# Splitting the q and k projections into bf16 parts: a minus-identity matmul and three ScalarE copies in place of three Pool passes

## The chip, the cores and the metric

One core of a Trainium2 chip runs one program, once. The metric is the device time of one execution in microseconds. Engines: PE (TensorE, matrix multiply), DVE (VectorE), ACT (ScalarE), POOL (GpSimd) and SP (SyncE, which here issues all DMAs). Each engine takes its instructions in order, and they wait for one another through semaphores.

## The reference, cut to what matters

For each of 8 batches of 512 tokens with 256 channels (x) and 128 context channels (ctx):

```
n   = layernorm(x)
q,k,v   = n @ Wq + bq,  n @ Wk + bk,  n @ Wv + bv          # 16 heads of 16
qc,kc,vc= n @ Wcq + bcq, ctx @ Wck + bck, ctx @ Wcv + bcv
y   = softmax(causal(q k^T / 4)) v + softmax(qc kc^T / 4) vc
x1  = x + tanh(g_xattn) * (y @ Wp + bp)
out = x1 + tanh(g_ffn) * bitffn(layernorm(x1))   # quantised, 1024 hidden, 3-tap convolution, silu
```

All in float32. The kernel multiplies q by k in bf16, so it carries each of q, k, qc and kc as three bf16 parts whose sum is the float32 value: high = bf16(a), mid = bf16(a - high), low = bf16(a - high - mid). The parts are stacked along the contraction axis (6 blocks of 16 rows), so one matmul of 96 rows sums the six products of parts that matter.

## The kernel before, in words

A batch is an iteration of 128 units: 4 groups of 4 heads, 8 steps (4 key tiles of self-attention, 4 of the context), 4 heads. A unit is one head's score tile: PE multiplies (`attend`, L1108, into one of two slots of ps_st), ACT takes the exp (L694), and once in four units PE weighs the values (L1090). PE may fill a slot only when the exp of two units before is done. Beside these units stand all other steps, each at a unit given by hand in the table AT; `plan()` makes the list of one iteration, and every engine runs the same list, doing the steps that are its own. Iteration b does the attention of batch b, the FFN and output of batch b-1 (steps with `ahead` -1) and the loading, norm, projection and row maxima of batch b+1 (`ahead` 1; past unit 127 they go over into the next iteration). Iterations -1, 0, 1, 7 and 8 are written out; 2 to 6 are one Fori loop body.

The row maxima (`maxima`, PE L1066 and L1068 into two slots, DVE L869) are spread by `spread_maxima` over windows of units, where its table WORK of costs in PE and DVE sees the least load. Within a unit, steps that take no bank stand before those that take one (FILLS), then `attend`, then the maxima.

The projection is done in two halves of the channels: half 1 at unit 122 and half 0 at unit 57, six tiles each, 3 units apart: q, k, qc, kc, then values v and vc. Of a tile (n) that starts in unit u: PE does `project` in u and `project_end` in u+1 (L1041, L1043; each a 128x512 float32 matmul, two instructions in the trace) into one of three banks of the tensor misc; ACT copies the bank plus bias to `parts[0]` in bf16 (`high`, u+2, L661) and to `rest` in float32 (`free_projection`, u+3, L667), which frees the bank; the Pool subtracts the high part from `rest`, rounds it to `parts[1]`, and subtracts that to `parts[2]` (`rest`, u+3, L586, L588, L590). SP then sends the three parts to DRAM (`parts_out`, u+5), brings them back by heads into the stacks (`blocks`, u+8, three DMAs) and repeats blocks within the stack (`repeats`, u+11). `parts` and `rest` have two slots: `high` of tile n waits for the DMA of tile n-2. For v and vc, `rest` is DVE's addition of the bias (L852).

Beside half 0 stands the FFN's hidden layer of the batch before, eight tiles 4 units apart from unit 44: `hidden` (PE L1177) takes a bank, `unscale` (DVE L932) frees it, then the taps: ACT L718 and L723, the Pool's addition `add_right` (L607), DVE's `left_tap` (L938), ACT's tanh (L728), DVE's `silu` (L943).

The three banks of misc are used in turn: the nth fill of the program takes bank n mod 3 (`number_uses`), and waits until the bank's former use is freed. Because the number of fills per iteration is a multiple of three, the loop body can use the same banks each time.

Of the kernel before, what the change touches and what calls it, by code (L numbers as in the profile page):

```python
# [54 lines left out]
def width(step):  # L55
# [13 lines left out]
    "projection_gap": 3, "high_lag": 2, "full_lag": 1, "values_lag": 3, "projection_1": 122, "projection_0": 57,  # L69
# [7 lines left out]
    "ffn_norm": 22, "quantise": 32, "z_turn": 41, "hidden": 44, "hidden_gap": 4, "unscale_lag": 1, "mid_lag": 2,  # L77
# [19 lines left out]
def plan(first=False):  # L97
# [52 lines left out]
    for i in range(NF):  # L150
        at = AT["hidden"] + AT["hidden_gap"] * i
# [46 lines left out]
    for unit in range(ALL):  # L198
# [9 lines left out]
        "respread": (4, 0), "ffn_out": (4, 0), "ffn_out_end": (4, 0), "free_projection": (0, 0), "divide": (0, 2),  # L208
# [7 lines left out]
def spread_maxima(more):  # L216

    load = []
    for unit in range(ALL):
# [5 lines left out]
        for name, _, args in more[unit]:  # L225
            for n in range(2):
                both[n] += WORK.get(name, (0, 0))[n]
            if name == "rest" and args[1] >= len(KINDS):
                both[1] += 3
# [15 lines left out]

def iteration(b):

    return [step for step in plan(b == 0) if 0 <= b + step[1] < B]


def number_uses():
    numbers, freed = {}, set()
# [12 lines left out]
USES = NUMBERS[4, "z_turn", ()] - NUMBERS[3, "z_turn", ()]  # L265


def use_of(b, name, *args):

    if isinstance(b, int):  # L270
        n = NUMBERS[b, name, args]
        return n % MISC, n // MISC

    n = NUMBERS[3, name, args] - 3 * USES
    return n % MISC, b * (USES // MISC) + n // MISC


def run(eng, todo):

    def take(steps, b):
        for name, ahead, args in steps:
# [42 lines left out]
def flamingo_layer(nc, x, ctx_in, g_xattn, g_ffn, Wk, bk, Wq, bq, Wv, bv, Wck, bck, Wcq, bcq, Wcv, bcv,  # L326
                   Wp, bp, w1, conv_w, conv_b, w2, out):
    with ExitStack() as stack:
# [13 lines left out]
        ident_bf = sb("ident_bf", [P, P], BF16)  # L342
        ones = sb("ones", [P, P])
# [23 lines left out]
        rest = sb("rest", [P, 2, T])  # L367
# [47 lines left out]
        high_ready, rest_ready, mid_ready, low_ready = sem("high_ready"), sem("rest_ready"), sem("mid_ready"), sem("low_ready")  # L415
# [60 lines left out]
        def _(sp):  # L476
# [78 lines left out]
        def _(pool):  # L555
            for m in (ident, ident_bf, mask_q, mask_k):
# [6 lines left out]
            pool.wait_ge(zeroed, 5)  # L563
# [682 lines left out]
```

## Time and profile before

| | us |
|---|---|
| median of 3 runs | 1415.4 |
| lowest, highest | 1415.04, 1424.17 |
| span of the profiled execution, first to last instruction | 1416.4 |

The profiled execution's own time is known as its span, 1416.4 us, which is 1.0 above the median. In all that is read from the profile, busy time is the time in which an engine has an instruction of the program in work; the idle time before an instruction is put down to what released it, or to "issue" where the profile shows nothing that it waited for. The ends of PE's matmuls are modelled, so its rows are best read from start to start.

### The profile page before, as it was taken

What the parts mean: (1) busy time and instruction counts of PE and PEld (TensorE: products, weight loads), DVE (VectorE), ACT (ScalarE), POOL (GpSimd) and SP (SyncE); (2) the same over time, 40 slices, a digit from 0 to 9 for tenths busy, and PEclk for the clock granted to TensorE, in tenths of its full rate; (3) what the DMA queues carried; (4) which work ended last, traced back from release to release, by engine and by line L of the source; (5) the groups of instructions that cost most, each with busy time, mean ns of one, the idle gap of its engine ahead of it and who ended that gap; (6) DMA issues with size and microseconds to landing.
All of it is one profiled execution on the core that took longest, in us unless ns stands there. A gap on an engine that the chain in (4) does not pass through costs nothing.

```text
span 1416.4 us, 22696 instructions
## 1 busy us (share of the span) xinstructions
PE 1135.9 (80%) x6950; PEld 515.3 (36%) x6950; DVE 1016.2 (72%) x2012; ACT 782.7 (55%) x1538; POOL 508.1 (36%) x451
## 2 busy tenths in 40 slices
PE   4388899788988889787897889887897889897622
PEld 2143435333343334343343334433353334432301
DVE  4378575978677884878668884879759785886374
ACT  1034666585556745585456754476555855586240
POOL 6241404261423533162432634144332624232133
PEclk9589999998999999999999989999998998999755
DMA  4543324232160505223060503305051412500000
GB/s 138 123 99 74 79 57 112 61 85 51 37 152 2 135 2 129 61 68 68 30 161 1 133 3 98 93 23 113 17 136 38 102 35 56 110 2 1 16 0 15
DMA packets 82692, 96.12 MB, mean 68 GB/s; under 512 B 10615, under 2 KB 79226, under 8 KB 79482
## 3 DMA queue, kind: packets, MB, share of 16 engines
q1 hardware_dynamic: 82554, 94.43, 27.8%
q8 instruction: 69, 1.13, 0.3%
q14 instruction: 69, 0.57, 0.1%
HBM read 39.35 MB, written 29.36 MB: 49 GB/s over the span
## 4 chain that ended last, share of the span: by engine, by line
PE 43%; DVE 26%; issue 14%; ACT 8%; POOL 4%; DMA 2%; SPq 1%; DVEq 1%; ACTq 0%; POOLq 0%
DVE maxima L869 9%; PE ps_max L1066 9%; PE ps_y L1090 8%; PE ps_st L1108 7%; PE misc L1041 5%; ACT probs L694 3%; DVE act_max L949 3%; PE misc L1210 2%; PE misc L1151 2%; PE misc L1048 2%; DVE act L969 1%; DVE stats L809 1%; DVE taps L938 1%; PE misc L1125 1%; ACT taps L718 1%
## 5 line engine op out<-in xcount | busy, mean ns | idle before, releaser
L694 ACT ACTIVATE probs<-ps_st 128x512 f32<-128x512 f32 (+3 forms) x1024 | 517.3, 518 | 447.0 <-PE ps_st L1108 224.4
L869 DVE TENSOR_REDUCE maxima<-ps_max 128x1 f32<-128x512 f32 (+3 forms) x864 | 555.6, 665 | 279.3 <-PE ps_max L1068 168.5
L1066 PE MATMUL ps_max<-stack_kc,stack_qc 96*128 96x512 bf16 x512 | 216.5, 425 | 71.9 <-DVE maxima L869 64.8
L1090 PE MATMUL ps_y<-probs,val 128*17 128x512 f32 (+3 forms) x2048 | 243.5, 549 | 6.3 <-ACT y_raw L684 4.5
L1108 PE MATMUL ps_st<-stack_qc,stack_kc 98*128 98x512 bf16 x512 | 206.6, 410 | 18.0 <-ACT probs L694 15.6
L1066 PE MATMUL ps_max<-stack_k,stack_q 96*128 96x384 bf16 (+3 forms) x512 | 146.9, 320 | 35.0 <-DVE maxima L869 20.2
L1108 PE MATMUL ps_st<-stack_q,stack_k 98*128 98x256 bf16 (+3 forms) x512 | 160.4, 318 | 17.9 <-ACT probs L694 12.1
L596 POOL TENSOR_TENSOR shifts<-shifts_full,shifts 8x512 bf16<-8x512 f32 x32 | 38.6, 1206 | 323.2 <-ACT shifts_full L675 323.2
L1066 PEld LDWEIGHTS ps_max<-stack_kc,stack_qc 96*128 96x128 bf16 x512 | 51.1, 100 | 218.5 <-DVE maxima L869 169.2
L607 POOL TENSOR_TENSOR taps<-taps,scaled 128x512 f32<-128x512 f32 x64 | 82.2, 1284 | 134.5 <-ACT scaled L723 134.4
L586 POOL TENSOR_TENSOR rest<-rest,parts 128x512 f32<-128x512 f32 x64 | 75.0, 1172 | 124.7 <-ACT rest L667 124.7
L1111 PE MATMUL ps_st<-mask_k,ident_bf 128*128 128x128 bf16 x512 | 116.1, 228 | 0.0
L1068 PE MATMUL ps_max<-mask_q,ident_bf 128*128 128x128 bf16 x512 | 105.0, 230 | 0.0
L1066 PEld LDWEIGHTS ps_max<-stack_k,stack_q 96*128 96x128 bf16 x512 | 52.0, 102 | 135.7 <-DVE maxima L869 71.5
L637 POOL TENSOR_TENSOR scaled<-act,unscale 128x512 f32<-128x512 f32 x64 | 81.7, 1289 | 42.9 <-ACT unscale L733 29.4
L1108 PEld LDWEIGHTS ps_st<-stack_q,stack_k 98*128 98x128 bf16 x512 | 51.7, 101 | 100.0 <-ACT probs L694 65.9
L1108 PEld LDWEIGHTS ps_st<-stack_qc,stack_kc 98*128 98x128 bf16 x512 | 51.7, 101 | 78.8 <-ACT probs L694 52.4
L590 POOL TENSOR_TENSOR parts<-rest,parts 128x512 bf16<-128x512 f32 x64 | 78.1, 1220 | 5.0
L588 POOL TENSOR_TENSOR parts<-rest,zero 128x512 bf16<-128x512 f32 x64 | 72.4, 1131 | 5.0
L938 DVE SCALAR_TENSOR_TENSOR taps<-hid,conv_taps,taps 128x512 f32<-128x512 f32 x64 | 58.5, 914 | 15.4 <-POOL taps L607 15.4
L611 POOL TENSOR_TENSOR diag<-ident,tok 128x512 f32<-128x512 f32 x16 | 20.7, 1291 | 130.5 <-DVE tok L963 78.6
L1111 PEld LDWEIGHTS ps_st<-mask_k,ident_bf 128*128 128x128 bf16 x512 | 52.7, 103 | 38.5 <-issue 18.9
(144 smaller groups left out, 1639.4 us busy)
## 6 DMA issues: line engine op xcount, KB each, us to landing
split_parts<-parts SPq DMA_DIRECT2D x64, 384.0 KB, 3.5
stack_q<-split_parts SPq DMA_DIRECT2D x48, 128.0 KB, 3.5
stack_k<-split_parts SPq DMA_DIRECT2D x48, 128.0 KB, 3.8
stack_qc<-split_parts SPq DMA_DIRECT2D x48, 128.0 KB, 3.9
stack_kc<-split_parts SPq DMA_DIRECT2D x48, 128.0 KB, 3.8
x_in<-in_x_dram SPq DMA_DIRECT2D x8, 512.0 KB, 5.0
stack_q<-stack_q SPq DMA_DIRECT2D x16, 256.0 KB, 3.2
stack_k<-stack_k SPq DMA_DIRECT2D x16, 256.0 KB, 3.3
```

Of the source, the lines that this page charges most:

```text
L586: pool.tensor_tensor(slot, slot, parts[:, n % 2, 0, :], ALU.subtract).then_inc(rest_ready, 1)
L590: pool.tensor_tensor(parts[:, n % 2, 2, :], slot, parts[:, n % 2, 1, :], ALU.subtract).then_inc(low_ready, 1)
L607: pool.tensor_tensor(tap, tap, right[:, i % 2, :], ALU.add).then_inc(two_taps, 1)
L637: pool.tensor_tensor(scaled[:, i % 2, :], act2[:, i, :], rescale[:, :], ALU.mult).then_inc(scaled_ready, 1)
L694: act.activation(probs[:, s % 2, hh, 0:w], ps_st[:, hh % 2, 0:w], ACT.Exp, scale=SCALE).then_inc(probs_ready, 1)
L869: dve.tensor_reduce(maxima[:, g % 2, t, typ * GH + h0:typ * GH + h0 + n], src, AX.X, ALU.max, negate=True).then_inc(max_done, 1)
L938: dve.scalar_tensor_tensor(tap, hid[:, i % 2, 0:T], conv_taps[:, i, 0:1], tap, ALU.mult, ALU.add).then_inc(all_taps, 1)
L1066: mm = pe.matmul(o, q[0:KR, head, t * P:(t + 1) * P], key[0:KR, head, 0:w], start=True, stop=(typ == 1))
L1068: mm = pe.matmul(o[:, w - P:w], ident_bf[:, :], mask_q[:, :], start=False, stop=True)
L1090: mm = pe.matmul(ps_y[32 * hh:32 * hh + D + 1, T - w:T], val[:, typ, j, g * GH + hh, :], probs[:, s % 2, hh, 0:w], start=(j == 0), stop=(j ...
L1108: mm = pe.matmul(o, key[0:KS_ROWS, head, j * P:(j + 1) * P], q[0:KS_ROWS, head, T - w:T], start=True, stop=(typ == 1))
L1111: mm = pe.matmul(o[:, 0:P], ident_bf[:, :], mask_k[:, :], start=False, stop=True)
```

## The change

Of a q or k tile that starts in unit u, ACT now makes all three parts, and PE subtracts in the bank: ACT copies bank plus bias to `parts[0]` (u+2); PE multiplies the minus identity by that part into the same bank, which leaves a - high (`less`, first in unit u+3); ACT copies bank plus bias to `parts[1]` (u+3); PE subtracts it too (`less`, first in u+4); ACT copies to `parts[2]` and frees the bank (u+4, where the bank was freed in u+3 before). The Pool has no part in it, and the tensor `rest` is gone. SP's `parts_out`, `blocks` and `repeats` stay at u+5, u+8 and u+11, and `parts_out` waits for the freed bank. The steps stay at their units: the lists in AT give the same numbers as the start and gap before. Two costs of WORK change: `less` is in it with 2 of PE, and `values` with 3 of DVE has its own name.

Banks are given out otherwise: a fill takes the bank that came free first in the order of the plan (`place_uses`), since the tiles of q and k now hold theirs for longer than the other uses. The iterations are then not alike, and the Fori loop is written out: ten iterations of straight code.

```diff
-    "projection_gap": 3, "high_lag": 2, "full_lag": 1, "values_lag": 3, "projection_1": 122, "projection_0": 57,
+    "high_lag": 2, "part_gap": 1, "less_lag": 1, "values_lag": 3, "projection_0": [57, 60, 63, 66, 69, 72], "projection_1": [122, 125, 128, 131, 134, 137],
...
-    def projection(unit, ahead, half):
-        for n in range(len(KINDS) + 2):
-            at = unit + AT["projection_gap"] * n
+    def projection(ahead, half):
+        for n, at in enumerate(AT[f"projection_{half}"]):
             put(at, "project", ahead, half, n)
             put(at + 1, "project_end", ahead, half, n)
-            high = at + AT["high_lag"]
-            put(high, "high", ahead, half, n)
-
-            put(high + AT["full_lag"] if n < len(KINDS) else at + AT["values_lag"], "free_projection", ahead, half, n)
-            put(at + AT["values_lag"], "rest", ahead, half, n)
             if n < len(KINDS):
-                put(at + 5, "parts_out", ahead, half, n)
-                put(at + 8, "blocks", ahead, half, n)
-                put(at + 11, "repeats", ahead, half, n)
-
-    projection(AT["projection_1"], 1, 1)
-    projection(AT["projection_0"], 1, 0)
+                for part in range(3):
+                    put(at + AT["high_lag"] + AT["part_gap"] * part, "part", ahead, half, n, part)
+                for part in range(2):
+                    put(at + AT["high_lag"] + AT["part_gap"] * part + AT["less_lag"], "less", ahead, half, n, part)
+                low = at + AT["high_lag"] + 2 * AT["part_gap"]
+                put(low, "free_projection", ahead, half, n)
+                put(low + 1, "parts_out", ahead, half, n)
+                put(low + 4, "blocks", ahead, half, n)
+                put(low + 7, "repeats", ahead, half, n)
+            else:
+                put(at + AT["values_lag"], "values", ahead, half, n)
+                put(at + AT["values_lag"], "free_projection", ahead, half, n)
+
+    projection(1, 1)
+    projection(1, 0)
...
-        "respread": (4, 0), ..., "free_projection": (0, 0), "divide": (0, 2),
+        "respread": (4, 0), ..., "less": (2, 0), "values": (0, 3), "divide": (0, 2),
...
+def place_uses():
+
+    places, open_banks, turns = {}, list(range(MISC)), [0] * MISC
     for b in range(-1, B + 1):
         for name, ahead, args in iteration(b):
             if name in FILLS:
-                use = len(numbers)
-                assert use < MISC or use - MISC in freed, (name, args)
-                numbers[b + ahead, name, args] = use
+                bank = open_banks.pop(0)
+                places[b + ahead, name, args] = bank, turns[bank]
+                turns[bank] += 1
             elif name in FREES:
-                freed.add(numbers[b + ahead, FILLS[FREES.index(name)], args])
-    return numbers
-
-
-NUMBERS = number_uses()
-USES = NUMBERS[4, "z_turn", ()] - NUMBERS[3, "z_turn", ()]
+                open_banks.append(places[b + ahead, FILLS[FREES.index(name)], args][0])
+    return places
...
-    take(iteration(-1), -1)
-    take(iteration(0), 0)
-    take(iteration(1), 1)
-    with eng.Fori(2, B - 1) as b:
-        take(plan(), b)
-    take(iteration(B - 1), B - 1)
-    take(iteration(B), B)
...
+    for b in range(-1, B + 1):
+        for name, ahead, args in iteration(b):
...
-                sp.wait_ge(low_ready, b * 2 * len(KINDS) + half * len(KINDS) + n + 1)
+                wait_freed(sp, b, "project", half, n)
...
-            def rest_of(b, half, n):
-                if n >= len(KINDS):
-                    return
-                nth = b * 2 * len(KINDS) + half * len(KINDS) + n
-
-                slot = rest[:, n % 2, :]
-                pool.wait_ge(high_ready, nth + 1)
-                wait_freed(pool, b, "project", half, n)
-                pool.tensor_tensor(slot, slot, parts[:, n % 2, 0, :], ALU.subtract).then_inc(rest_ready, 1)
-                pool.wait_ge(rest_ready, nth + 1)
-                pool.tensor_tensor(parts[:, n % 2, 1, :], slot, zero[:, :].to_broadcast([P, T]), ALU.add).then_inc(mid_ready, 1)
-                pool.wait_ge(mid_ready, nth + 1)
-                pool.tensor_tensor(parts[:, n % 2, 2, :], slot, parts[:, n % 2, 1, :], ALU.subtract).then_inc(low_ready, 1)
...
-            def high(b, half, n):
-                if n < len(KINDS):
-
-
+            def part_of(b, half, n, part):
+                nth = b * 2 * len(KINDS) + half * len(KINDS) + n
+                if part == 0:
                     wait_filled(act, b, "project", half, n)
                     wait(act, parts_out[n % 2], (b * len(KINDS) + (half * len(KINDS) + n) // 2) * 16)
-                    bank, biases = bank_of(b, "project", half, n), bias[KINDS[n]][:, half:half + 1]
-                    act.activation(parts[:, n % 2, 0, :], bank, ACT.Identity, bias=biases).then_inc(high_ready, 1)
-
-            def full(b, half, n):
-                if n < len(KINDS):
-
-                    bank, biases = bank_of(b, "project", half, n), bias[KINDS[n]][:, half:half + 1]
-                    free(act.activation(rest[:, n % 2, :], bank, ACT.Identity, bias=biases), b, "project", half, n)
+                else:
+                    act.wait_ge(part_taken[part - 1], nth + 1)
+                bank, biases = bank_of(b, "project", half, n), bias[KINDS[n]][:, half:half + 1]
+                ins = act.activation(parts[:, n % 2, part, :], bank, ACT.Identity, bias=biases)
+                if part < 2:
+                    ins.then_inc(part_ready[part], 1)
+                else:
+                    free(ins, b, "project", half, n)
...
+            def less(b, half, n, part):
+
+                nth = b * 2 * len(KINDS) + half * len(KINDS) + n
+                pe.wait_ge(part_ready[part], nth + 1)
+                pe.matmul(bank_of(b, "project", half, n), minus_bf[:, :], parts[:, n % 2, part, :], start=False, stop=True,
+                          skip_group_check=True).then_inc(part_taken[part], 1)
```

## Rows read from the trace of the kernel before

**Rows 1.** Page, part 1: busy us of an engine (share of the span), instructions.
```profile
PE 1135.9 (80%) x6950; PEld 515.3 (36%) x6950; DVE 1016.2 (72%) x2012; ACT 782.7 (55%) x1538; POOL 508.1 (36%) x451
```

**Rows 2.** Windows: stretch, length, busy us (instructions) by engine, granted clock, DMA share, GB/s.
```profile
1183.50:1212.10 28.60, 28.20 (x183) 14.50 (x184) 15.54 (x29) 16.64 (x34) 14.08 (x13) 1.00 0.51 116
612.70:640.30 27.60, 23.28 (x137) 10.93 (x136) 20.80 (x32) 21.96 (x41) 21.92 (x18) 1.00 0.44 103
```

**Rows 3.** Chain that ended last, 612.7 to 640.3 us: shares, then start and us of pieces.
```profile
by line: issue 20.0%; PE misc L1041 8.2%; PE ps_y L1090 7.1%; DVE maxima L869 6.9%; POOL parts L588 5.0%; POOL rest L586 4.9%; POOL taps L607 4.7%; PE ps_max L1066 4.4%; PE misc L1177 4.4%; ACT rest L667 4.3%; PE ps_st L1108 4.3%; ACT probs
...
628.49 1.28 POOL taps L607
```

**Rows 4.** Timeline of PE at two back edges; last the window after the first.
```profile
543.44 1.12 PE L1041 MATMUL misc<-xT,w_qc 128*128 128x512 f32 x2 [2.52 <-issue]
...
707.05 1.12 PE L1041 MATMUL misc<-xT,w_qc 128*128 128x512 f32 x2 [2.95 <-issue]
...
545.00:548.00 3.00, 3.00 (x8) 1.06 (x6) 0.69 (x1) 0.83 (x2) 2.84 (x3) 0.50 0.53 131
```

**Rows 5.** Timeline of ACT: the copy of zqT in iterations 1, 2 and 6.
```profile
271.80 1.02 ACT L706 ACTIVATE zqT<-misc 128x1024 bf16<-128x1024 bf16 x1
...
431.32 1.02 ACT L706 ACTIVATE zqT<-misc 128x1024 bf16<-128x1024 bf16 x1
...
1083.45 1.02 ACT L706 ACTIVATE zqT<-misc 128x1024 bf16<-128x1024 bf16 x1
```

**Rows 6.** Timeline, half 1 before iteration 7: start us, us, engine, line, operation.
```profile
1187.66 0.38 PE L1108 MATMUL ps_st<-stack_qc,stack_kc 98*128 98x512 bf16 x1
...
1187.88 1.02 PE L1041 MATMUL misc<-xT,w_q 128*128 128x512 f32 x2
...
1189.63 1.07 PE L1041 MATMUL misc<-xT,w_k 128*128 128x512 f32 x2
1189.65 0.68 ACT L661 ACTIVATE parts<-misc,b_q 128x512 bf16<-128x512 f32 x1
...
1190.70 0.70 ACT L667 ACTIVATE rest<-misc,b_q 128x512 f32<-128x512 f32 x1
...
1192.07 1.07 PE L1041 MATMUL misc<-xT,w_k 128*128 128x512 f32 x2
...
1193.89 0.68 ACT L661 ACTIVATE parts<-misc,b_k 128x512 bf16<-128x512 f32 x1
1193.92 1.07 PE L1041 MATMUL misc<-xT,w_qc 128*128 128x512 f32 x2
```

**Rows 7.** Line L661 (min/median/max ns), its idle time by cause; two of those waits.
```profile
L661 ACT ACTIVATE parts<-misc,b_kc x16: 687/687/720, 41.2 to 1202.8; 128x512 bf16<-128x512 f32 x16
...
  DMA split_parts<-parts: 21.3, 10
...
169.80 0.69 ACT L661 ACTIVATE parts<-misc,b_kc 128x512 bf16<-128x512 f32 x1 [3.20 <-DMA split_parts<-parts]
...
392.34 0.69 ACT L661 ACTIVATE parts<-misc,b_kc 128x512 bf16<-128x512 f32 x1 [2.24 <-DMA split_parts<-parts]
```

**Rows 8.** Page, part 5, the Pool's passes: busy us, mean ns, idle before.
```profile
L586 POOL TENSOR_TENSOR rest<-rest,parts 128x512 f32<-128x512 f32 x64 | 75.0, 1172 | 124.7 <-ACT rest L667 124.7
...
L590 POOL TENSOR_TENSOR parts<-rest,parts 128x512 bf16<-128x512 f32 x64 | 78.1, 1220 | 5.0
```

**Rows 9.** Timeline at half 0: PE waits for a bank.
```profile
619.28 0.60 PE L1177 MATMUL misc<-zqT,w1T 128*128 128x512 bf16 x2 [1.25 <-ACT rest L667]
```

**Rows 10.** Line L938 over the span, then its group in 612.7 to 640.3 us.
```profile
L938 DVE SCALAR_TENSOR_TENSOR taps<-hid,conv_taps,taps x64: 735/744/1821, 283.6 to 1378.4; 128x512 f32<-128x512 f32 x64
...
L938 DVE SCALAR_TENSOR_TENSOR taps<-hid,conv_taps,taps 128x512 f32<-128x512 f32 x4 | 4.4, 1092 | 1.7 <-POOL taps L607 1.7
```

**Rows 11.** Timeline of the prologue: first Pool pass, first DMA of parts.
```profile
29.80 1.15 POOL L586 TENSOR_TENSOR rest<-rest,parts 128x512 f32<-128x512 f32 x1 [13.07 <-ACT rest L667]
...
33.33 0.37 SPq L505 DMA_DIRECT2D split_parts<-parts  x1
```

More of the change, by code:

```diff
@@ L150, in plan @@
     for i in range(NF):
-        at = AT["hidden"] + AT["hidden_gap"] * i
+        at = AT["hidden"][i]
         put(at, "hidden", -1, i)
@@ L227, in spread_maxima @@
                 both[n] += WORK.get(name, (0, 0))[n]
-            if name == "rest" and args[1] >= len(KINDS):
-                both[1] += 3
         load.append(both)
@@ L243, in spread_maxima @@
     return behind
+PLANS = {first: plan(first) for first in (True, False)}
 def iteration(b):
-    return [step for step in plan(b == 0) if 0 <= b + step[1] < B]
-def number_uses():
-    numbers, freed = {}, set()
+    return [step for step in PLANS[b == 0] if 0 <= b + step[1] < B]
+def place_uses():
+    places, open_banks, turns = {}, list(range(MISC)), [0] * MISC
     for b in range(-1, B + 1):
@@ L414, in flamingo_layer @@
         filled, freed = [sem(f"filled{n}") for n in range(MISC)], [sem(f"freed{n}") for n in range(MISC)]
-        high_ready, rest_ready, mid_ready, low_ready = sem("high_ready"), sem("rest_ready"), sem("mid_ready"), sem("low_ready")
+        part_ready = [sem(f"part_ready{n}") for n in range(2)]
+        part_taken = [sem(f"part_taken{n}") for n in range(2)]
         parts_out, blocks_in = [sem(f"parts_out{n}") for n in range(2)], [sem(f"blocks_in{n}") for n in range(2)]
@@ L555, in _ @@
         def _(pool):
-            for m in (ident, ident_bf, mask_q, mask_k):
+            for m in (ident, ident_bf, minus_bf, mask_q, mask_k):
                 pool.memset(m[:, :], 0.0).then_inc(zeroed, 1)
@@ L562, in _ @@
             pool.memset(hid[:, :, T + 1:T + 2], 0.0).then_inc(const_ready, 1)
-            pool.wait_ge(zeroed, 5)
-            for m in (ident, ident_bf):
-                pool.affine_select(out=m[:, :], in_=m[:, :], compare_op=ALU.not_equal, fill=1.0, base=0,
+            pool.wait_ge(zeroed, 6)
+            for m, diagonal_is in ((ident, 1.0), (ident_bf, 1.0), (minus_bf, -1.0)):
+                pool.affine_select(out=m[:, :], in_=m[:, :], compare_op=ALU.not_equal, fill=diagonal_is, base=0,
                                    pattern=[[-1, P]], channel_multiplier=1).then_inc(const_ready, 1)
@@ L639, in _ @@
             run(pool, dict(add_bias=add_bias, add_right=add_right, diagonal=diagonal, rediagonal=rediagonal,
-                           rest=rest_of, shift_low=shift_low, divide=divide, scale=scale))
+                           shift_low=shift_low, divide=divide, scale=scale))
         @block.scalar
@@ L733, in respread_copy @@
                 free(act.activation(rescale[:, :], bank_of(b, "respread"), ACT.Copy), b, "respread")
[L735 to L736 removed]
+            run(act, dict(norm_copy=norm_copy, part=part_of, shift_high=shift_high_of, attend=attend, copy_y=copy_y,
+                          y_copy=y_copy, z_copy=z_copy, spread_copy=spread_copy, mid_tap=mid_tap_of, right_tap=right_tap_of, tanh=tanh,
                           respread_copy=respread_copy))
@@ L979, in result @@
                 free(ins, b, "ffn_out", n)
-            run(dve, {"weights": weights, "abs_mean": abs_mean, "weights_copy": weights_copy, "norm": norm, "rest": values, "maxima": maxima_of, "divide": divide,
+            run(dve, {"weights": weights, "abs_mean": abs_mean, "weights_copy": weights_copy, "norm": norm, "values": values, "maxima": maxima_of, "divide": divide,
                       "add_residual": add_residual, "ffn_norm": ffn_norm, "quantise": quantise, "unscale": unscale_of,
@@ L1212, in ffn_out_part @@
                 return mm
-            run(pe, dict(abs_total=abs_total, weights_turn=weights_turn, norm_turn=norm_turn, project=project, project_end=project_end, combine_end=combine_end, maxima=maxima_of, shift=shift, attend=attend,
+            run(pe, dict(abs_total=abs_total, weights_turn=weights_turn, norm_turn=norm_turn, project=project, project_end=project_end, less=less, combine_end=combine_end, maxima=maxima_of, shift=shift, attend=attend,
                          finish=finish, turn=turn, y_turn=y_turn, combine=combine, z_turn=z_turn, spread=spread,
```

21 lines of the change are left out of this document (7 added, 14 removed).

## The prediction

> **What bounds the kernel now.** I began with the busy shares [rows 1]: no engine is full (PE 80%, ACT 55%, POOL 36%), so the span is a sequence of stages with different limits, and what an edit is worth has to be read stage by stage. A stage is placed by counting the exps of ACT (L694): there are 128 in each iteration, one for each unit of the plan, so the nth exp is unit n mod 128. The projection of q and k sits in two places: units 122 to 137 (half 1, going over into the next iteration) and units 57 to 72 (half 0, beside the FFN's hidden layer). The windows show them differently [rows 2]. At half 1 (1183.5 to 1212.1) PE is busy for 28.2 of 28.6 us, while ACT has 16.6, DVE 15.5 and POOL 14.1: this stage is bound by PE, and nothing but PE's own time and waits counts. At half 0 (612.7 to 640.3) no one is full in 27.6 us: PE 23.3, ACT 22.0, POOL 21.9, DVE 20.8. It is a ring of engines that wait for each other, and the chain of that stretch [rows 3] passes through all of them; the Pool has 5.0 + 4.9 + 4.7 = 14.6% of it directly, 4.0 us: two of the passes that the change removes (10%, 2.7 us) and one tap addition (1.3 us) that stood in the Pool's queue behind them. The third thing that the trace shows is at the loop's back edge: each of its four passes has a hole in which PE waits for "issue" 2.5 to 2.95 us (the shortest and the longest are shown), and after it can stand a stretch with the granted clock at 0.50, the 1.2 GHz level [rows 4].
>
> **Term A, the loop unrolled.** The banks are now given out in the order in which they come free, so the iterations are no longer alike and the Fori over five of them is gone. The price is read from the marks of one ACT instruction per iteration, the copy of zqT [rows 5]: from 271.80 to 431.32 there is no back edge, 159.5 us; from 431.32 to 1083.45 there are four iterations with one back edge each, 652.1 us. 652.1 - 4 x 159.5 = 14.1 us, 3.5 per edge: 2.5 to 2.95 of hole and the rest the low clock. Straight code is already in the trace (the first marks), with no such hole, so I take -14.1 whole. Bounds: -16 if the clock's share was partly hidden, -9 if unrolled code brings some holes of its own.
>
> **Term B, half 1, seven times (batches 1 to 7).** Each q or k tile gets two bf16 matmuls of 512 columns with a 128x128 weight. Such a matmul takes 0.22 us from start to start (1187.66 to 1187.88) [rows 6]; 8 x 0.22 = 1.7 us for a half of a batch, and as PE is full there, on the path. Then PE waits, which it did not: the first `less` stands first in unit +3, ahead of the next tile's `project` and of the attention scores, and needs the first ACT copy, which ACT makes in unit +2. Where the old trace has PE starting unit +3 (1189.63) that copy has only just started (1189.65, 0.68 us long) [rows 6]. So PE would wait 0.8 us (0.7 of the copy and 0.1 for the semaphore), and behind it in PE's queue are half a projection, the scores for ACT's next exp and a row-maximum matmul for DVE. The same comparison for the k tile (1193.89 against 1193.92) gives 0.8 us again [rows 6]; in the rows of qc and kc ACT's copy ends before PE gets there, and I take 0 to 0.3 for both. Second `less`, one unit later: the copy it needs lies where the second copy lies today (1190.70) [rows 6], while PE comes to it at 1192.07 or later, so no wait. The third copy (0.69 us [rows 7]) goes before the exp of unit +4 and is ACT's; ACT has 12 us free of 28.6 there, so I cost it at nothing; its cover is gone if ACT gets behind PE by more than the two slots of ps_st. In return PE gets nothing from the Pool's leaving. Sum 1.7 + 1.6 + 0.3 = 3.6 us, times 7 = +25. Bounds: +12 if every wait is made up later (only the 1.7 stay), +34 if each of the four first waits costs 0.8.
>
> **Term C, half 0 beside the FFN, six times.** Added: 1.7 us of PE, four ACT copies less none, 4 x 0.69 = 2.8 us of ACT, and two ring trips PE-ACT-PE per tile. ACT's copies come to 24.7 of 27.6 us, PE to 25.0: both near full. Removed: the Pool's twelve passes (1.17 us on average for the first of a tile, 1.22 for the last [rows 8]), of 4.0 us on the chain, and one wait of PE, 1.25 us, where `hidden` of tile 4 took the bank that `rest` had just freed [rows 9]; following the new order by hand, that tile gets the bank of `shift`, free for two units. What is late next is ACT. Giving 4.0 + 1.2 and taking 1.7 + 2.8 leaves -0.7 per time; I take -0.5, x6 = -3. Bounds: -3.5 each (-21) if ACT's copies fall in its idle 5.6 us, +2.8 each (+17) if ACT is the bound and the Pool was only standing beside it.
>
> A rule of the Trainium skill speaks for more than that: SBUF — State Buffer, section "SBUF: two separate sides", says that a VectorE operation with two SBUF inputs and a GpSimd operation exclude each other for a whole instruction. The trace agrees in kind: `left_tap` takes 1.09 us on average in this stretch against a median of 0.74 [rows 10]. Worked out from these rows that is 4 x 0.35 = 1.4 us of DVE per time, 8 us in six; but DVE idles for 6.8 us of the 27.6, so the sum above is made without it, and with it term C would be -11.
>
> **Term D, the rest.** With batch 0 in the prologue the chain runs copy, copy, three Pool passes (29.80 to 33.3), DMA [rows 11]; the new one runs copy, matmul, copy, matmul, copy, and is ready about 1.6 us sooner. What follows is a row of DMAs on SP, each behind the landing of the last, so the whole row moves: -1.6 (bounds -3 and +1.5, if PE, held up by the waits in its queue, starts the later tiles later). In iteration 0 ACT waits 3.2 us for the parts' DMA at half 0 [rows 7], because the Pool is late with them and there are two slots. The new order has the parts ready some 3 us sooner, so this goes; against it stand 1.7 of PE and 0.5 of waits: -1. The same wait before the kc copy (2.2 us in iteration 2) stands in a stretch where PE is full, so its end gives nothing. SP's own queue keeps its order and positions; it now waits for the freed bank in place of the Pool's last pass. `maxima` are spread slightly otherwise (20 in place of 22 by unit 15), one of them next to `shift`: 0, bounds 0 and +5.
>
> **The sum.** -14.1 + 25 - 3 - 1.6 - 1 = +5.3. The profiled execution's span is 1416.4 us, 1.0 above the median of the three runs (1415.4); so 1420.7 in terms of the median, 1421.
>
> **Rivals.** (1) Faster: the ring at half 0 opens. For it: the Pool on 14.6% of the chain, busy 21.9 of 27.6 us. Against it: ACT and PE are as busy. -3.5 x 6 = -21; half 1 costs only its 1.7 x 7 = +12; -14.1 - 1.6 - 3: -28, 1388. (2) Slower: ACT becomes the bound at half 0, and each first `less` holds up PE's queue. It decides from the point at which ACT, with 24.7 us of work and now also waiting for PE twice per tile, has no idle time left in the stretch: +2.8 x 6 = 17, +34 for half 1, -14.1 and 0 for the rest: +37, 1452. (3) Slower by the clock: PE's short waits let it fall. From rows: 3.0 us at the 0.50 level give 1.5 us of loss [rows 4]; once in each of 13 halves is 20 us on top of the sum, 1440. Against it: the old half 0 has a 1.25 us wait of PE [rows 9] and its window reads 1.00 [rows 2]; the clock fell only after holes of 2.5 us and more. The Trainium skill has this as a rule (TensorE: Matmul & The Clock Gate, section "A second HAM failure mode: psum-queue depth-cycling": micro-idles between matmul groups that cycle through PSUM banks make the clock swing). (4) The change is not what it says: if the loop's holes come back as holes of unrolled code, A is -9 or less and the time 1426; it lies within my forecast.
>
> **How the numbers follow.** What a measurement of this kernel can tell from no change is about 1%, 14 us: below 1401 is faster, above 1430 slower. Chances: my sum, with its smaller errors (1406 to 1434), 0.45; rival 1, 0.24; rival 2, 0.22; rival 3, 0.09. Of my own case some 0.03 lies above 1430 and 0.02 below 1401. So faster 0.25, same 0.42 (0.40 of my case and the mild ends of the rivals), slower 0.33. The likeliest case's own range is 1406 to 1434. The range that should hold 8 in 10 goes from rival 1 to rival 2 and leaves out their far ends: 1388 to 1449.
>
> **What would show it.** In the profile after: no "issue" hole of 2.5 us on PE between iterations, and marks of zqT 160 us apart or, with B and C, some 162 to 163; the window of half 1 some 3 to 4 us longer with PE waiting about 0.8 us for ACT's part at two tiles; the window of half 0 within 1 us of 27.6 with ACT near 25; POOL busy down by 225 us; no wait of `left_tap` for the Pool. I am wrong if half 0 changes by more than 2 us either way, if the first `less` of q and k doesn't wait at half 1, or if the clock leaves 1.00 in these stretches.

## The result and the profile after

| | us |
|---|---|
| after, median of 6 runs | 1430.7 (1427.3 to 1431.5) |
| before, median of 6 runs | 1415.4 (1410.9 to 1424.2) |
| ratio, 95% interval | 1.009 (1.006 to 1.012) |
| span of the profiled execution after | 1428.7 |

The change makes the kernel slower by 0.9%, 13 us by the ratio. Against the forecast of 1421 this is 10 us above, inside the range.

The busy shares of the page answer to [rows 1]: the Pool has lost 224 us, ACT has gained 43, and PE 21.

```profile
PE 1156.9 (81%) x7025; PEld 523.8 (37%) x7078; DVE 1000.5 (70%) x2012; ACT 825.3 (58%) x1602; POOL 284.4 (20%) x261
```

The windows of the two stretches of the projection and of the units behind half 0 (columns as in [rows 2]; the first two answer to the rows there):

```profile
1192.80:1223.80 31.00, 29.15 (x187) 14.99 (x188) 14.34 (x27) 19.72 (x39) 0.72 (x1) 1.00 0.54 133
947.90:975.00 27.10, 23.97 (x140) 11.76 (x142) 17.71 (x30) 23.89 (x44) 7.23 (x7) 1.00 0.50 112
647.20:655.00 7.80, 5.20 (x41) 1.91 (x39) 6.56 (x11) 4.74 (x13) 1.77 (x2) 1.00 0.70 163
655.00:665.80 10.80, 10.26 (x54) 3.23 (x56) 8.79 (x15) 5.95 (x12) 0.00 (x0) 0.69 0.23 39
```

Half 1 takes 31.0 us where it took 28.6. Half 0 takes 27.1 where it took 27.6, and the Pool is down there from 21.9 busy us to 7.2. The third and fourth row are units 72 to 79 and 80 to 87, 18.6 us together; the fourth has a granted clock of 0.69, and PE is busy for 10.3 of its 10.8 us. In the trace of before the same 16 units take between 14.7 and 17.2 us in iterations 1 to 6; after the change they take 18.6 to 19.9.

The marks of the zqT copy, iterations 2 and 6, answer to [rows 5]:

```profile
437.08 1.02 ACT L681 ACTIVATE zqT<-misc 128x1024 bf16<-128x1024 bf16 x1
...
1091.31 1.02 ACT L681 ACTIVATE zqT<-misc 128x1024 bf16<-128x1024 bf16 x1
```

They are 654.2 us apart, 163.6 per iteration; before they were 652.1 apart, with four back edges between them. So the loop's cost is gone, and at least as much has come back within the iterations. The three waits of PE for an ACT copy at half 1 before iteration 7, the stretch of [rows 6]:

```profile
1199.67 1.02 PE L1023 MATMUL misc<-xT,w_k 128*128 128x512 f32 x2 [0.83 <-ACT parts L638]
...
1204.56 0.39 PE L1012 MATMUL misc<-parts,minus_bf 128*128 128x512 bf16 x1 [0.55 <-ACT parts L638]
...
1210.07 0.39 PE L1012 MATMUL misc<-parts,minus_bf 128*128 128x512 bf16 x1 [0.23 <-ACT parts L638]
```

0.83 at the q tile, 0.55 at k, and 0.23 at the second `less` of qc, where I had forecast none. Some records of `less` are missing from the trace (98 of 128 matmuls), so the first wait shows at the instruction behind it. The ACT copies (L638, answers to [rows 7]) now wait for `less`, and the wait for the parts' DMA has gone from 21.3 to 0.3 us:

```profile
L638 ACT ACTIVATE parts<-misc,b_kc x48: 681/687/714, 40.5 to 1215.1; 128x512 bf16<-128x512 f32 x48
...
  PE misc L1012: 17.5, 25
...
  DMA split_parts<-parts: 0.3, 1
```

`left_tap` at half 0, answers to [rows 10]: 0.74 us where it was 1.09, and it waits for nothing.

```profile
L913 DVE SCALAR_TENSOR_TENSOR taps<-hid,conv_taps,taps 128x512 f32<-128x512 f32 x4 | 3.0, 742 | 0.0
```

The prologue, answers to [rows 11]: three copies with a matmul between them, and the first DMA of parts at 32.97 where it stood at 33.33. The first exp of iteration 0 still comes no sooner, at 86.0 us where it came at 85.6.

```profile
28.73 0.69 ACT L638 ACTIVATE parts<-misc,b_q 128x512 bf16<-128x512 f32 x1 [3.89 <-PE misc L1023]
...
30.12 0.69 ACT L638 ACTIVATE parts<-misc,b_q 128x512 bf16<-128x512 f32 x1 [0.70 <-PE misc L1012]
...
32.25 0.69 ACT L638 ACTIVATE parts<-misc,b_q 128x512 bf16<-128x512 f32 x1 [1.45 <-PE misc L1012]
32.97 0.37 SPq L495 DMA_DIRECT2D split_parts<-parts  x1
```

### The profile page after: what moved, and what is told of

It is laid out like the page before. It is cut to its first block, busy times and chain, and to the rows that moved or that the text cites. A ratio compares the mean times of both kernels' runs of the same rounds, so it can differ in the third digit from the quotient of the medians.

```text
span 1428.7 us, 19656 instructions
## 1 busy us (share of the span) xinstructions
PE 1156.9 (81%) x7025; PEld 523.8 (37%) x7078; DVE 1000.5 (70%) x2012; ACT 825.3 (58%) x1602; POOL 284.4 (20%) x261
## 4 chain that ended last, share of the span: by engine, by line
PE 46%; DVE 29%; ACT 11%; issue 8%; POOL 3%; DMA 2%; SPq 1%; DVEq 0%; ACTq 0%; POOLq 0%
DVE maxima L844 12%; PE ps_max L1048 9%; PE ps_y L1072 9%; PE ps_st L1090 8%; PE misc L1023 5%; ACT probs L669 4%; ACT parts L638 3%; DVE act_max L924 2%; PE misc L1030 2%; PE misc L1192 2%; PE misc L1133 2%; DVE act L944 2%; POOL scaled L613 2%; PE misc L1012 1%; ACT taps L693 1%
## 5 line engine op out<-in xcount | busy, mean ns | idle before, releaser
L1048 PE MATMUL ps_max<-stack_kc,stack_qc 96*128 96x512 bf16 x512 | 223.4, 440 | 72.6 <-DVE maxima L844 63.5
L1090 PE MATMUL ps_st<-stack_qc,stack_kc 98*128 98x512 bf16 x512 | 211.4, 419 | 17.6 <-ACT probs L669 15.6
L605 POOL TENSOR_TENSOR y_self<-y_self,y_ctx 128x256 f32<-128x256 f32 x32 | 23.2, 726 | 300.1 <-DVE y_ctx L858 300.1
L1072 PEld LDWEIGHTS ps_y<-probs,val 128*17 128x17 f32 x2048 | 35.2, 97 | 85.1 <-issue 53.1
L693 ACT ACTIVATE taps<-hid,conv_bias,conv_taps 128x512 f32<-128x512 f32 x64 | 52.1, 815 | 18.3 <-DVE hid L907 18.3
L924 DVE TENSOR_REDUCE act_max<-act 128x64 f32<-128x512 f32 x64 | 62.7, 1015 | 0.0
L1050 PEld LDWEIGHTS ps_max<-mask_q,ident_bf 128*128 128x128 bf16 x512 | 52.3, 102 | 18.7 <-issue 2.3
```

Source lines behind the costliest of these rows:

```text
L693: act.activation(taps[:, i % SLOTS, :], hid[:, i % 2, 1:T + 1], ACT.Identity, bias=conv_bias[:, i:i + 1], scale=conv_taps[:, i, 1:2]).then ...
L924: dve.tensor_reduce(act_max[:, part], act2[:, :, part].rearrange("p i t -> p t i"), AX.X, ALU.max, apply_absolute_value=True).then_inc(act ...
L1048: mm = pe.matmul(o, q[0:KR, head, t * P:(t + 1) * P], key[0:KR, head, 0:w], start=True, stop=(typ == 1))
L1050: mm = pe.matmul(o[:, w - P:w], ident_bf[:, :], mask_q[:, :], start=False, stop=True)
L1072: mm = pe.matmul(ps_y[32 * hh:32 * hh + D + 1, T - w:T], val[:, typ, j, g * GH + hh, :], probs[:, s % 2, hh, 0:w], start=(j == 0), stop=(j ...
L1090: mm = pe.matmul(o, key[0:KS_ROWS, head, j * P:(j + 1) * P], q[0:KS_ROWS, head, T - w:T], start=True, stop=(typ == 1))
```

## The experiments

Times of different jobs are compared by their ratio to the runs of before on the same chip (1415 to 1423 us, median by job); a ratio is turned into us with 1415.4. The diff of each is against the run that is named with it. Units are counted by the exps as in the prediction; the window of half 1 is units 120 to 15 of the next iteration, that of half 0 is units 56 to 71. e1, e4, e5, e6, e7 and e8 rest on four executions each, so a difference between one of them and another run is known to some 10 us; differences among after, e2, e3, e9, e10 and e11 are known to 5 or 6.

| run | what | ratio (95%) | us to before |
|---|---|---|---|
| after | the change | 1.0091 (1.0064 to 1.0118) | +12.9 |
| e1_unrolled | before, loop written out | 0.9865 (0.9806 to 0.9925) | -19.1 |
| e10_unrolled_again | the same, more executions | 0.9813 (0.9785 to 0.9842) | -26.5 |
| e4_banks | e1 and the bank rule | 0.9849 (0.978 to 0.9917) | -21.4 |
| e5_no_pool | e1 without the Pool's passes | 0.9731 (0.9696 to 0.9766) | -38.1 |
| e6_no_less | e2 without the matmuls | 0.9722 (0.966 to 0.9785) | -39.3 |
| e2_less_free_in_plan | after, maxima as before | 0.9961 (0.994 to 0.9983) | -5.5 |
| e8_less_twice | e2, twice the matmuls | 1.0169 (1.0106 to 1.0233) | +23.9 |
| e3_less_after_fills | after, less behind the fills | 0.9955 (0.9935 to 0.9975) | -6.4 |
| e7_both | e2 and e3 | 0.9852 (0.9791 to 0.9912) | -20.9 |
| e9_maxima_moved | e1, maxima as after | 1.0076 (1.0048 to 1.0104) | +10.8 |
| e11_one_back | after, one maximum put back | 0.9897 (0.9865 to 0.9929) | -14.6 |

**e1_unrolled and e10_unrolled_again: the loop.**

```diff
-    take(iteration(-1), -1)
-    take(iteration(0), 0)
-    take(iteration(1), 1)
-    with eng.Fori(2, B - 1) as b:
-        take(plan(), b)
-    take(iteration(B - 1), B - 1)
-    take(iteration(B), B)
+    for b in range(-1, B + 1):
+        take(iteration(b), b)
```

> The kernel before with the loop alone written out. Theory: the four back edges cost 14.1 us (3.5 each), so 1401 us, ratio 0.990, no hole of 2.5 us on PE between iterations, zqT marks 159.5 us apart throughout. Rival: straight code brings stalls of its own or the clock falls elsewhere instead, 1408 to 1416.

> Run e1 once more, on the chip and beside the runs of before that e9 is measured with, with more rounds: its first interval (0.981 to 0.993) can't tell a gain of 14 us from one of 25. Theory from the marks: 14 us, ratio 0.990. Rival (the loop costs more than its back edges show, through the clock and the stages behind): 19 us or more, 0.9865 or lower.

Measured: 19 us less, then 26 (22 to 30). The rival that unrolling brings nothing is out. My 14 lies inside the first interval (11 to 27) and outside the second, tighter one. The marks of the second run, iterations 2 and 6:

```profile
433.21 1.02 ACT L701 ACTIVATE zqT<-misc 128x1024 bf16<-128x1024 bf16 x1
...
1064.14 1.02 ACT L701 ACTIVATE zqT<-misc 128x1024 bf16<-128x1024 bf16 x1
```

630.9 us, 157.7 per iteration, where I had put 159.5. That number was a single interval of the old trace, and iterations of straight code differ: in this run iterations 1 to 6 take 156.9 to 160.4 us from first exp to first exp, in the profile of e1 156.7 to 157.1. They differ by where the clock falls, and the interval that I used had such a fall at units 81 to 86 (the row is shown under Rivals below). With 157.7 the subtraction gives 652.1 - 4 x 157.7 = 21.3 us for the four edges. The windows of half 1, half 0, units 72 to 79 and 80 to 87 serve for all that follows:

```profile
1163.90:1192.50 28.60, 28.17 (x183) 14.49 (x184) 15.55 (x29) 16.66 (x34) 14.08 (x13) 1.00 0.48 116
607.60:635.30 27.70, 23.03 (x136) 11.02 (x137) 20.86 (x32) 21.94 (x41) 21.89 (x18) 1.00 0.45 108
635.30:641.40 6.10, 4.69 (x40) 1.74 (x38) 5.67 (x10) 4.64 (x13) 2.02 (x3) 1.00 0.80 173
641.40:649.90 8.50, 7.65 (x55) 2.82 (x55) 8.03 (x13) 5.85 (x13) 0.00 (x0) 1.00 0.49 87
```

**e5_no_pool: the most that the Pool's leaving can give.**

```diff
-                pool.tensor_tensor(slot, slot, parts[:, n % 2, 0, :], ALU.subtract).then_inc(rest_ready, 1)
...
-                pool.tensor_tensor(parts[:, n % 2, 2, :], slot, parts[:, n % 2, 1, :], ALU.subtract).then_inc(low_ready, 1)
...
-                sp.wait_ge(low_ready, b * 2 * len(KINDS) + half * len(KINDS) + n + 1)
+                wait_freed(sp, b, "project", half, n)
```

> The kernel before, loop written out, without the Pool's three passes and with nothing in their place; SP sends the parts once the bank is freed. It leaves out the middle and low parts (they stay zero). It measures the most that the Pool's leaving can give. Theory: beside run e1 the units 56 to 71 lose 1.5 to 2.5 us per iteration, the prologue 1.6, iteration 0 some 3: 12 to 20 us less than e1, 1381 to 1389. Rival 1 (the ring opens): 3.5 us per iteration, 25 to 30 less, about 1374. Rival 2 (the Pool only stood beside it): under 6 us less, 1395 or more.

19 us less than e1 in the same job by the ratios, 15.5 by the medians, both inside the theory's range of 12 to 20. The split between the loop and the Pool is loose: if the loop is put at the 26 of e10, 12 us are left for the Pool. Both together, 38 us (33 to 43), stand firmer. Half 1 and half 0:

```profile
1143.60:1172.20 28.60, 28.14 (x183) 14.52 (x184) 15.54 (x29) 16.57 (x34) 0.72 (x1) 1.00 0.60 144
600.00:625.50 25.50, 22.71 (x135) 11.08 (x136) 18.52 (x32) 21.59 (x40) 7.34 (x7) 1.00 0.47 108
```

Half 1 is unchanged at 28.6, as PE alone bounds it. Half 0 goes from 27.7 to 25.5: 2.2 us, not the 3.5 of rival 1 and not nothing. In iteration 0 units 64 to 71 take 9.7 us in place of 12.5, the wait for the DMA; yet the whole iteration is no shorter (139.2 us, 138.9 in e1), so those 2.8 us are lost again at other units.

**e6_no_less: the third copy, and by difference the matmuls.**

```diff
-                         less=less, combine_end=combine_end, ...
+                         combine_end=combine_end, ...
...
-                else:
-                    act.wait_ge(part_taken[part - 1], nth + 1)
```

> Run e2 (the changed kernel with the maxima put back, 1412 us) without the less matmuls and without the waits of ACT for them: three ACT copies, new banks, nothing of PE. It leaves out the subtraction, so all three parts are the high part. Beside run e5 (no Pool, two copies, 1379 us) it prices the third copy and the later freeing; beside e2 it prices the matmuls with their waits. Theory: the third copy costs 0.5 to 1 us at half 0 and nothing at half 1, 1382 to 1388, and the matmuls with their waits have the remaining 24 to 30 us. Rival (ACT is the bound at half 0): third copy 2.8 us each, 1396 or more.

```profile
1146.00:1174.70 28.70, 27.90 (x183) 14.29 (x180) 15.55 (x29) 18.86 (x38) 0.72 (x1) 1.00 0.59 141
601.60:627.00 25.40, 23.32 (x137) 11.02 (x136) 18.48 (x32) 23.41 (x44) 7.17 (x7) 1.00 0.49 113
```

28.7 and 25.4 us, within 0.1 of e5: four more ACT copies in a stretch where ACT was busy for 21.6 of 25.5 us (23.4 of 25.4 with them) cost nothing there. In e6 ACT doesn't wait for PE, as it would in my second rival; but with those waits, in e2 below, half 0 takes 27.2 us, less than the 27.6 of before, so the rival's 2.8 us more aren't there. ACT as the bound falls by the two together. The whole run is level with e5 (0.9722 and 0.9731).

**e8_less_twice: PE's own time.**

```diff
                 pe.matmul(bank_of(b, "project", half, n), minus_bf[:, :], parts[:, n % 2, part, :], start=False, stop=True,
-                          skip_group_check=True).then_inc(part_taken[part], 1)
+                          skip_group_check=True)
+                pe.matmul(bank_of(b, "project", half, n), minus_bf[:, :], nought[:, :], start=False, stop=True,
+                          skip_group_check=True).then_inc(part_taken[part], 1)
```

> Run e2 (1412 us) with a second matmul of the same size behind each less, minus the identity times zeros, which waits for nothing: it adds PE's own time alone, 0.22 us each, 16 per batch. Theory: half 1 is bound by PE, so 1.7 us each for seven, and half 0 gives 0.5 to 1.7 us for six: 12 + 3 to 10, 1427 to 1434. Rival: PE's time hides in its waits for ACT and only the waits cost, 1412 to 1420.

The windows of e2, half 1, half 0, units 72 to 79 and 80 to 87:

```profile
1170.70:1202.10 31.40, 29.31 (x189) 15.03 (x189) 15.62 (x29) 19.72 (x38) 0.73 (x1) 1.00 0.54 131
619.10:646.30 27.20, 24.23 (x142) 12.00 (x144) 18.70 (x32) 23.96 (x44) 7.23 (x7) 1.00 0.50 110
804.70:810.80 6.10, 4.75 (x40) 1.80 (x38) 5.44 (x10) 4.63 (x12) 1.79 (x2) 1.00 0.80 169
810.80:819.30 8.50, 7.58 (x52) 2.82 (x55) 8.02 (x14) 5.86 (x12) 0.00 (x0) 1.00 0.44 89
```

and those of e8, half 1 and half 0:

```profile
1201.50:1234.70 33.20, 31.57 (x199) 15.89 (x197) 15.70 (x29) 20.03 (x39) 0.72 (x1) 1.00 0.54 132
629.80:658.70 28.90, 26.43 (x153) 12.66 (x152) 18.72 (x32) 24.34 (x44) 7.20 (x7) 1.00 0.51 116
```

33.2 - 31.4 = 1.8 and 28.9 - 27.2 = 1.7, against 8 x 0.22 = 1.7 of matmul: paid in full in both stretches, 29 us (20 to 39) in the whole run for 128 matmuls of 0.22 us (28). The run stands at 1439, above the 1427 to 1434 that I expected. So the matmuls of the change can be priced from e6 to e2: half 1 31.4 - 28.7 = 2.7 us, of which 1.7 is their own time and 1.0 waiting; half 0 27.2 - 25.4 = 1.8, as much as their own time. PE does wait for ACT's parts there too, 1.4 us in this window of e2, but a wait of 0.8 us for ACT's y_raw that e6 has is gone, so the waits at half 0 don't add up to a price. In the whole run e2 is 34 us above e6 (24 to 43), of which 28 would be the matmuls themselves. 5.2 us of it lie ahead of the first exp, which comes at 82.0 us in e6 and at 87.2 in e2.

**e4_banks: the bank rule alone.** The edit puts `place_uses` of the change in place of `number_uses` into e1.

> Run e1 (the kernel before, loop written out, 1394 us) with the new rule for banks alone: a fill takes the bank that came free first. Theory: the wait of hidden tile 4 for the bank of rest (1.25 us at half 0) goes and nothing else changes: 0.5 to 1.2 us for six iterations, 1387 to 1391. Rival: the ring at half 0 takes it up elsewhere, 1392 to 1397, or the new order makes other fills wait, over 1400.

Level with e1 in the same measure (0.9849 and 0.9865, intervals of 0.006): the wait of 1.25 us at `hidden` [rows 9] was not worth anything that I can see. So the 1387 to 1391 of the theory isn't seen, and the first rival (1392 to 1397) fits. The windows of half 0 in iterations 1 and 3 of its profile:

```profile
292.20:319.50 27.30, 23.08 (x137) 11.05 (x136) 21.39 (x32) 21.52 (x41) 21.97 (x18) 1.00 0.44 105
609.30:639.20 29.90, 26.13 (x137) 11.72 (x136) 21.84 (x32) 21.66 (x41) 22.22 (x18) 0.89 0.45 109
```

In iterations 1 and 5, where the clock reads 1.00, half 0 takes 27.3 us against 27.7 in e1 and e10, 0.4 us of the 1.25; in iterations 3 and 4 it takes 29.9 at a clock of 0.89. What the rule gives or costs under 1% of the run stays open.

**e2_less_free_in_plan: the maxima.** Worked out from `plan()`, the cost of `less` in WORK moves five of the 108 row maxima of an iteration: from units 0, 1, 61, 64 and 125 to 18, 21, 73, 81 and 120.

```diff
-        ..., "less": (2, 0), "values": (0, 3), ...
+        ..., "less": (0, 0), "values": (0, 3), ...
```

> The changed kernel with the cost of less in WORK at 0, so that the row maxima stand in nearly the units where they stood before. Theory: the two maxima moved out of units 56 to 71 into 72 to 87 make PE idle at unit 79, and the clock then falls to 0.50 over units 80 to 86 where the 512-wide context tiles stand; with them back, units 72 to 87 take 15.5 to 16.5 us instead of 19 and the time is 1430 - 3 x 6 = about 1412. Rival: the fall comes from the flow of the new tiles (banks, copies), not from the maxima: units 72 to 87 stay at 18.5 us or more, time 1426 to 1436.

1412, as the theory had it, 18 us less than the change (13 to 23), with the 108 maxima in the very units of before. Units 72 to 79 take 6.1 and 80 to 87 take 8.5 us at a clock of 1.00 (the last two rows of e2 above), where the change has 7.8 and 10.8 at 0.69.

**e9_maxima_moved: the same five in the old kernel.**

```diff
             if n < len(KINDS):
+                put(at + 3, "less", ahead, half, n, 0)
+                put(at + 4, "less", ahead, half, n, 1)
                 put(at + 5, "parts_out", ahead, half, n)
...
-        "respread": (4, 0), ..., "free_projection": (0, 0), "divide": (0, 2),
+        "respread": (4, 0), ..., "free_projection": (0, 0), "less": (2, 0), "divide": (0, 2),
```

No engine has a step of that name here, so it only weighs in the plan.

> Run e1 (the kernel before, loop written out) with nothing but five row maxima per iteration in the units where the changed kernel has them (from 0, 1, 61, 64 and 125 to 18, 21, 73, 81 and 120); no work is added. Theory: the two moved behind unit 72 alone bring PE's idle time and the clock's fall over units 80 to 86, so units 72 to 87 take 17 to 19 us in place of 14.6 and the run is 12 to 20 us above e1. Rival: it needs the fuller PE and ACT of the new tiles as well; then units 72 to 87 stay under 16 us and the run is within 6 us of e1.

Not 12 to 20 us above e1 but 30, and 37 above e10, which is the comparison within one job. The two windows, units 72 to 79 and 80 to 87:

```profile
642.60:650.40 7.80, 5.20 (x41) 1.91 (x39) 6.56 (x11) 4.74 (x13) 2.06 (x3) 1.00 0.85 185
650.40:661.30 10.90, 10.36 (x56) 3.08 (x56) 8.80 (x15) 5.96 (x12) 0.00 (x0) 0.69 0.23 39
```

These are the change's windows almost to the row, in a kernel that has none of its work: the rival that the new tiles are needed is out.

**e11_one_back: which of the five.**

```diff
             counts[best] += 1
+        if g == 3:
+            counts[73], counts[64] = counts[73] - 1, counts[64] + 1
```

> The changed kernel (1430.7 us) with a single row maximum per iteration put back, from unit 73 to unit 64. Theory: this one fills the two slots of ps_max at unit 73, PE then waits 1.4 us for DVE at unit 78, and the clock falls for units 80 to 86; with it back, units 72 to 79 take 6.1 us in place of 7.8 and 80 to 87 take 8.5 in place of 10.8 to 12, some 4 us in each of six iterations, 1405 to 1412. Rival: the second one (64 to 81) or all five together bring the fall; then units 80 to 87 stay at 10.8 or more and the time is 1420 or more.

27 us less than the change, from one row maximum per iteration; the median of 1404 is just below the expected 1405 to 1412. Of the 28.4 us between the two profiles 22.6 lie in units 72 to 87 of iterations 1 to 6. Units 72 to 79 and 80 to 87:

```profile
633.80:639.90 6.10, 4.76 (x40) 1.82 (x39) 5.44 (x10) 4.61 (x12) 1.81 (x2) 1.00 0.78 176
639.90:649.00 9.10, 7.96 (x52) 2.92 (x56) 8.63 (x15) 5.86 (x12) 0.00 (x0) 1.00 0.39 71
```

One back gives more than all five back: e11 is 9 us (4 to 15) below e2. So the maximum at unit 73 costs 27 us and the other four moves together give 9. Most of the 9 is in iteration 0, 7.3 us of it between the profiles, 5.5 of these in its first eight units, where e2 has a low clock and the change, like e11 (10.3 us at 1.00), has none. The first eight units of iteration 0 in e2, then in the change:

```profile
87.20:103.10 15.90, 12.82 (x62) 7.27 (x62) 8.74 (x11) 8.50 (x16) 0.00 (x0) 0.79 0.78 170
86.00:96.30 10.30, 9.30 (x60) 5.35 (x60) 6.36 (x9) 8.28 (x15) 0.00 (x0) 1.00 0.78 180
```

Two of the four moves take a maximum away from units 0 and 1; that these two do it was not run by itself.

The chain behind the 27 us, in the profile of the change: one more maximum stands behind unit 73, DVE's tap, bias and silu steps queue behind it, both slots of ps_max are full at unit 78, and PE, whose queue holds the scores for ACT behind the next maximum, stands still for 1.4 us:

```profile
980.44 0.39 PE L1048 MATMUL ps_max<-stack_kc,stack_qc 96*128 96x512 bf16 x1 [1.39 <-DVE maxima L844]
...
981.86 0.38 PE L1090 MATMUL ps_st<-stack_qc,stack_kc 98*128 98x512 bf16 x1
...
983.29 0.64 PE L1090 MATMUL ps_st<-stack_qc,stack_kc 98*128 98x512 bf16 x1
```

In units 72 to 79 of e10 the longest wait of PE for DVE's maxima is 0.3 us:

```profile
640.18 0.39 PE L1061 MATMUL ps_max<-stack_kc,stack_qc 96*128 96x512 bf16 x1 [0.34 <-DVE maxima L864]
```

The same score matmul takes 0.38 us at 981.86 and 0.64 at 983.29: the clock has fallen between the two, some 2 us after the wait, and a window from 985 to 988 reads 0.50. The window of units 80 to 87, where the context tiles of 512 columns begin, reads 0.69 in this kernel's shortest case. A fall there costs 2.3 to 3.6 us (10.8 to 12.1 against 8.5).

That the maximum at unit 73 brings both the wait and the fall is shown. In the three kernels that have it (after, e3, e9) each of the 18 iterations 1 to 6 has the wait of 1.39 us, and units 80 to 87 read 0.61 to 0.70. In the other ten traces none of the 60 such iterations has it, and those units read 1.00 in 47, 0.82 or 0.83 in nine and 0.69 in four (one of before, two of e4, one of e7). So the fall also comes without the wait, only not each time, and that PE's standing still is what brings it is argued, not shown.

**e3_less_after_fills and e7_both: PE's waits.**

```diff
-        steps += sorted(more[unit], key=lambda step: step[0] in FILLS) + ...
+        steps += sorted(more[unit], key=lambda step: 2 if step[0] == "less" else step[0] in FILLS) + ...
```

> The changed kernel with less behind the steps that take a bank within its unit, so PE does half a projection before it waits for the ACT copy. Theory: PE's waits of 0.8 us at the q and k tiles of half 1, and of 0.7 to 0.8 us at half 0, go: 1.6 us a half, 1430 - 11 to -20 = 1410 to 1419. Rival: ACT's second and third copies then come later and hold up its exps by as much: 1426 to 1434.

> Runs e2 and e3 together: the cost of less in WORK at 0, and less behind the steps that take a bank. Theory: the two gains are of different causes (clock over units 80 to 86; PE's waits and iteration 0), so they add: 1412 - 18 = 1394, level with e1. Rival: e3's gain was the clock's too, then 1404 to 1412.

e3 gives 19 us, e7 gives 15 beside e2: the gains add, within their intervals. Half 1 and half 0 of e3:

```profile
1181.90:1212.50 30.60, 29.61 (x187) 14.79 (x187) 14.37 (x27) 19.16 (x39) 0.72 (x1) 1.00 0.55 134
615.50:641.90 26.40, 24.07 (x140) 11.69 (x142) 17.70 (x30) 23.95 (x44) 7.14 (x7) 1.00 0.48 115
```

Half 1 goes from 31.0 to 30.6 and half 0 from 27.1 to 26.4, 0.4 and 0.7 us, less than the 1.6 per half that I expected; over 13 halves that is 7 of the 19, and iteration 0 is 1.8 us shorter. Between the two profiles there are only 12.4 us (1428.7 and 1416.3), since the profiled execution of e3 is the slowest of its ten (1406 to 1418); so some 3.6 us of the profiles are left for places where the clock falls otherwise. What makes the other executions of e3 faster no trace shows. e3 keeps the hole behind unit 78.

## Why the prediction was right or wrong

**Stages.** Right: half 1 is bound by PE, which e5, e6 and e8 show. Incomplete: half 0, with PE busy in 23.3 of 27.6 us, pays each added microsecond of PE in full as well.

**Term A, -14.1.** Right in sign, too small: -19 (11 to 27 us gained) and, more tightly, -26 (22 to 30) measured. The step that failed is "159.5 us without a back edge": one interval, with a fall of the clock in it, taken as the price of straight code. My upper bound of -16 rested on it.

**Term B, +25.** The own time of 1.7 us is right (e8: 1.8). The waits: 0.8 at q was right (0.83), 0.8 at k was 0.55, 0 to 0.3 at qc and kc was 0.23, and of their sum of 1.6 us 1.0 stays. 2.7 in place of 3.6 us, seven times: +19.

**Term C, -3.** The net of -0.5 us per half 0 is what e2 shows (27.2 against 27.7), but by errors that cancel. The Pool and the bank were to give 5.2 us. The Pool alone gave 2.2 (e5), the bank alone 0.4 where the clock stayed (e4), and e6, which has both and the third copy, is 2.3 below the 27.7 of e10: most of what stood on the chain was not lost time. The third copy was to cost 2.8 us and cost nothing that these windows show. What the prediction quotes from the Trainium skill (SBUF — State Buffer, section "SBUF: two separate sides") is borne out in kind: `left_tap` falls from 1.09 to 0.74 us without the Pool beside it. What the shorter DVE steps gave is inside the 2.2.

**Term D.** The wait for the parts' DMA goes as I said, 2.8 us less over its eight units by e5, but iteration 0 as a whole doesn't get shorter by it. The prologue's DMA starts 0.4 us sooner, not 1.6: PE's matmuls there are slow (0.61 us where they are 0.39 later), and each stands between two copies. "The whole row moves" failed too: the first exp comes 0.4 us later than before, and 5.2 us later in e2 than in e6, which lacks the matmuls. The step that failed worst is the last: "`maxima` are spread slightly otherwise: 0, bounds 0 and +5". It is +18 by e2, and it decides the sign of the result: without it the change is 5 us faster than before (2 to 8). The prediction counted how many maxima had moved, and not what stood in DVE's queue where they went: the one at unit 73 costs 27 us, and the others give back 9 (e11).

**The sum by runs.** Loop -19 (e1), Pool -19 (e5), third copy, late freeing and banks -1 (e6), matmuls with their waits +34 (e2), maxima +18: +13. Each step is the difference of two neighbouring runs, so they add up to the measured time by construction; the first four are each known to some 10 us only. That the time came out within 10 us of the forecast is luck: A gave more than forecast and B cost less, the maxima cost 18 where nothing was set for them, and the errors ran in opposite directions.

**Rivals.** Rival 2 (1452) is refuted in its mechanism by e6 and e2: ACT is not the bound. Rival 3 was the right kind of cause at another place: the clock left 1.00 not in the stretches of the projection, both of which still read 1.00, but 8 units behind them, after a wait of PE for DVE and not for ACT. Against this rival the prediction said that the clock fell only after holes of 2.5 us and more, and that is a wrong reading of the old trace. There units 80 to 87 of iteration 1 read 0.69, and in them and the eight units ahead of them (318.5 to 335.7 us) PE waits for nothing longer than 0.7 us:

```profile
324.60:335.70 11.10, 10.31 (x55) 3.67 (x55) 8.53 (x15) 6.04 (x13) 0.00 (x0) 0.69 0.43 83
```

This is also the fall in the interval that term A was read from. Rivals 1 and 4 fall by e5 and e10.

The forecast signs in the profile: no hole between iterations, right; marks 162 to 163 apart, measured 163.6; half 1 longer by 3 to 4, measured 2.4; half 0 within 1 us, right (27.1), but with ACT busy for 23.9 us where I had said near 25; no wait of `left_tap` for the Pool, right; the Pool down by 225, measured 224.

## What to carry to other kernels

Where instructions of several engines are set by hand or by a planner, a cost that is entered for a new step is part of the change: compare the order of the steps that the planner moves, since here one row maximum cost 27 us, more than the 19 that moving all the `less` gained. A busy share of 84% on PE (23.3 of 27.6 us), for which all others wait, was no room: added PE time was paid in full. Measure the removal alone before judging the replacement: the loop and the Pool's leaving were worth 38 us together, and the two matmuls that came instead took back 34. Of the kernels here that do all the work, the old one with its loop written out is the fastest (0.981); the mended form of the change (e7, 0.985) can't be told from it by their intervals.

## What was not expected of the hardware

A wait of PE of 1.4 us, in a stretch with PE busy for 5.2 of 7.8 us, is followed by the 1.2 GHz level over most of the next 8 units (window 0.61 to 0.70) in all 18 iterations that have it; with a wait of 0.3 us there the window reads 1.00 in 47 of 60. The old half 0, with waits of 1.25 and 1.9 us but busy for 23.3 of 27.6 us, kept 1.00. So what cost 1.7 us where it stood (units 72 to 79, 7.8 against 6.1) was followed by a further 2.3 to 3.6 us over the next eight units.
